# A recommender forward pass on one core: the single-row loads of three embedding tiles become gathers, and the PSUM copies move from ScalarE to VectorE

**Profiler page.** How to read it: one execution, slowest core, us unless ns; L and a number is a source line. 1 busy time by engine, 2 the same in 40 slices (tenths; PEclk the granted TensorE clock), 3 DMA queues, 4 the chain that set the end, 5 groups by cost and what they waited for, 6 DMA issues and landing times.

```text
span 132.8 us, 2281 instructions
## 1 busy us (share of the span) xinstructions
PE 116.9 (88%) x476; PEld 78.6 (59%) x476; DVE 61.8 (47%) x135; ACT 24.0 (18%) x65; POOL 93.0 (70%) x106
## 2 busy tenths in 40 slices
PE   0590269999999999999999899999999999999990
PEld 0360137666666666656575465756566668888880
DVE  1500710644561777437564737464646505244540
ACT  0310111111211221203121112121212122333541
POOL 3778778777777777777777787787787787787400
PEclk9999999999999999999999999999999999999998
DMA  2999997956579898656833623833542542521211
GB/s 30 314 316 299 243 235 226 86 147 183 156 126 139 138 209 71 59 63 63 55 67 52 54 63 47 55 66 47 47 75 41 53 74 43 51 65 47 72 27 40
DMA packets 11245, 14.07 MB, mean 106 GB/s; under 512 B 3308, under 2 KB 8015, under 8 KB 11231
## 3 DMA queue, kind: packets, MB, share of 16 engines
q0 software_dynamic: 3104, 6.36, 37.5%
q1 hardware_dynamic: 4768, 3.80, 10.2%
q10 hardware_dynamic: 3359, 3.76, 10.2%
HBM read 13.65 MB, written 0.26 MB: 105 GB/s over the span
## 4 chain that ended last, share of the span: by engine, by line
POOL 68%; issue 22%; DMA 4%; PE 2%; POOLq 1%; DVE 0%; ACT 0%
POOL emb L298 68%; DMA emb<-in_L_rec_tables,row_idx 2%; DMA first_cat<-in_r_cat_features 2%; POOLq L85 1%; PE first_layer L420 1%; PE first_layer L435 1%; PE total L443 1%; ACT y L642 0%; PE turn L411 0%; PE total L430 0%; DVE first_row L481 0%; DVE first_lim L476 0%; DVE first_neg L478 0%
## 5 line engine op out<-in xcount | busy, mean ns | idle before, releaser
L298 POOL DMA_INDIRECT emb<-in_L_rec_tables,row_idx x95 | 89.6, 943 | 29.0 <-issue 29.0
L357 PE MATMUL first_layer<-emb_t,w 128*128 128x256 f32 x184 | 49.9, 396 | 0.0
L368 PE MATMUL total<-hot,block_rows 128*128 128x512 f32 (+1 forms) x98 | 49.4, 608 | 0.0
L357 PEld LDWEIGHTS first_layer<-emb_t,w 128*128 128x128 f32 x184 | 35.8, 200 | 20.9 <-issue 17.5
L549 DVE TENSOR_TENSOR emb_sum<-turn,emb_sum 128x256 f32<-128x256 f32 x44 | 18.6, 423 | 43.1 <-ACT emb_t L620 42.8
L525 DVE TENSOR_SCALAR hot<-total,row_no 128x512 f32<-128x512 f32 x49 | 35.2, 741 | 0.0
L620 ACT COPY emb_t<-turn 128x256 f32<-128x256 f32 x46 | 17.1, 372 | 90.4 <-PE turn L343 72.7
L343 PE MATMUL turn<-ident,emb 128*128 128x128 f32 x92 | 19.3, 294 | 7.5 <-DMA emb<-in_L_rec_tables,row_idx 7.5
L343 PEld LDWEIGHTS turn<-ident,emb 128*128 128x128 f32 x92 | 12.7, 148 | 15.0 <-DMA emb<-in_L_rec_tables,row_idx 11.2
L368 PEld LDWEIGHTS total<-hot,block_rows 128*128 128x128 f32 (+1 forms) x98 | 16.3, 196 | 6.4 <-issue 6.2
L420 PE MATMUL first_layer<-late_t,w 128*128 128x128 f32 x32 | 4.9, 281 | 0.0
(11 more groups left out here) (54 smaller groups left out, 36.1 us busy)
## 6 DMA issues: line engine op xcount, KB each, us to landing
emb<-in_L_rec_tables SPq DMA_DIRECT2D x256, 0.5 KB
block_rows<-in_L_rec_tables ACTq DMA_DIRECT2D x12, 256.0 KB, 6.2
w<-in_L_rec_W SPq DMA_DIRECT2D x2, 1152.0 KB, 14.4
emb<-in_L_rec_tables ACTq DMA_DIRECT2D x128, 0.5 KB
emb<-in_L_rec_tables,row_idx POOLq DMA_INDIRECT x95, 4.8
w<-in_L_rec_W SPq DMA_DIRECT2D x1, 768.0 KB, 5.8
w<-in_L_rec_W SPq DMA_DIRECT2D x1, 256.0 KB, 3.4
pick_cat<-in_r_cat_features ACTq DMA_DIRECT2D x1, 256.0 KB, 8.3
```

Source lines behind the costliest of these rows:

```text
L298: nc.gpsimd.indirect_dma_start(emb[:, t, c, :], None, rows, bass.IndirectOffsetOnAxis(ap=index, axis=0)).then_inc(landed, 16)
L357: mm = nc.tensor.matmul(first_half(k, q), w1[:, t, chunk(k)], emb_t[:, i % SLOTS, :], start=False, stop=False, skip_group_check=True)
L368: mm = nc.tensor.matmul(pick_bank[:, :], block_rows[0:n, j, :], hot[0:n, j % PICK_RING, :], start=(j == 0), stop=(j == PER))
```

**Timings so far.**

| | before |
|---|---|
| median time of 3 runs | 134.75 us |
| the profiled execution: its time, its span | 134.57 us, 132.8 us |
| TensorE matmul busy | 116.9 us (88%) |
| GpSimd busy | 93.0 us (70%) |
| VectorE busy | 61.8 us (47%) |
| ScalarE busy | 24.0 us (18%) |
| chain that ended last, by engine | GpSimd 68%, issue 22%, DMA 4%, TensorE 2% |
| granted TensorE clock, share of full speed | 0.996 |

**Task.**

```python
emb = jax.vmap(lambda tab, idx: tab[idx])(tables, cat_features)
emb_btd = jnp.transpose(emb, (1, 0, 2))
wide_num = jax.nn.relu(numerical @ w_wide + b_wide)
linear_output = jnp.sum(emb_btd, axis=1) + wide_num
x = jnp.concatenate([numerical, emb_btd.reshape(numerical.shape[0], T * D)], axis=1)
x = jax.nn.relu(x @ W1 + b1)
x = jax.nn.relu(x @ W2 + b2)
dnn_output = x @ W3 + b3
return jax.nn.sigmoid(dnn_output + linear_output)
```

**Modification.** The single-row loads, with their registers, byte places and semaphores, are removed; GpSimd gathers all 100 tiles. Table 0 goes to the head of the order of halves, and the second gather is of table 0, so its index needs no added table offset. VectorE makes the copies of the halves, of the late tiles and of the picked table's result that ScalarE made. ScalarE issues the 13 piece loads of the picked table one after the other instead of one per half, and keeps one relu and the sigmoids.

```diff
@@ -13,10 +12,6 @@
 LATE_TABLES = (23, 24)
 LATE = len(LATE_TABLES)
 SLOTS = 6
-BY_SYNC = [(0, 2), (0, 3)]
-BY_SCALAR = [(0, 1)]
-REGS = 32
-ROWS_A_STEP = 4
 PICK_TABLE = 12
 PICK_RING = 6
 PICK_PIECE = 4
...
@@ -44,14 +38,10 @@
-    assert all(t == 0 for t, c in BY_SYNC + BY_SCALAR)
-    OTHERS = [t for t in range(1, T) if t not in LATE_TABLES and t != PICK_TABLE]
-    PARTS = [(t, q) for t in OTHERS[:-4] for q in range(2)] + [(0, 0)]
-    PARTS += [(t, q) for t in OTHERS[-4:-1] for q in range(2)] + [(0, 1)]
-    PARTS += [(t, q) for t in OTHERS[-1:] for q in range(2)]
+    OTHERS = [t for t in range(T) if t not in LATE_TABLES and t != PICK_TABLE]
+    PARTS = [(t, q) for t in OTHERS for q in range(2)]
     LAST = len(PARTS)
-    assert HALF == 2 and LAST == (BODY - 1) * 2 and PARTS[0][1] == 0 and PARTS[1][1] == 1
+    assert HALF == 2 and LAST == (BODY - 1) * 2 and PARTS[:2] == [(0, 0), (0, 1)]
     PICK_PARTS = (2, LAST - 8)
...
@@ -65,21 +55,13 @@
         lo, hi = PICK_PARTS
         return range((i - lo) * BLOCKS // (hi - lo), (i + 1 - lo) * BLOCKS // (hi - lo)) if lo <= i < hi else range(0)
-    def rows_apart(t, c):
-        return (t, c) in BY_SYNC + BY_SCALAR
-    BODY_TILES = [(0, 0)] + [tile for i in range(LAST) for tile in tiles(i) if tile != (0, 0) and not rows_apart(*tile)]
-    assert BODY_TILES[1] == (1, 0)
+    BODY_TILES = [tile for i in range(LAST) for tile in tiles(i)]
+    assert BODY_TILES[:2] == [(0, 0), (0, 2)]
     def part_of(t, c):
         return PARTS.index((t, c % 2))
-    def by_pool(i):
-        return sum(not rows_apart(t, c) for t, c in tiles(i))
     rows = tables.rearrange("t v d -> (t v) d")
-    row_bytes = tables.bitcast(U8).rearrange("t v d -> t (v d)")
     ctx = ExitStack()
     with ctx:
...
@@ -246,36 +224,17 @@
             else:
                 eng.dma_start(block_rows[0:REST, PER, :], tables[PICK_TABLE, PER * P:V, :]).then_inc(blocks_loaded[i], 16)
-        def load_places(eng, t, c, lo):
-            regs = [eng.alloc_register(f"at{c}_{lo + i}") for i in range(REGS)]
-            eng.load(regs, cat_byte[t * CH + c:t * CH + c + 1, lo:lo + REGS])
-            return regs
-        def fetch_row(eng, reg, t, c, b):
-            at = eng.snap(reg, donate=True, min_val=0, max_val=(V - 1) * ROW)
-            eng.dma_start(emb[b:b + 1, t, c, :].bitcast(U8), row_bytes[t:t + 1, bass.ds(at, ROW)]
-                          ).then_inc(fetched[t, c], 16)
         block = ctx.enter_context(nc.Block())
         @block.sync
         def _(sp):
             with nc.allow_non_contiguous_dma(reason="one index for each partition"):
                 sp.dma_start(first_cat[:, :], cat[0:1, 0:P].rearrange("a p -> p a")).then_inc(first_loaded, 16)
-                sp.dma_start(next_cat[:, :], cat[1:2, 0:P].rearrange("a p -> p a")).then_inc(next_loaded, 16)
+                sp.dma_start(next_cat[:, :], cat[0:1, 2 * P:3 * P].rearrange("a p -> p a")).then_inc(next_loaded, 16)
             for i, loaded in enumerate(w1_loaded):
                 lo, hi = W1_CUTS[i], W1_CUTS[i + 1]
                 sp.dma_start(w1[:, lo:hi, :], W1[NUM + lo * D:NUM + hi * D, :].rearrange("(t d) n -> d t n", d=D)
                              ).then_inc(loaded, 16)
-            sp.wait_ge(bytes_ready, 1)
-            for t, c in BY_SYNC:
-                for lo in range(0, P, REGS):
-                    regs = load_places(sp, t, c, lo)
-                    for i in range(REGS):
-                        fetch_row(sp, regs[i], t, c, lo + i)
-                    del regs
             for c in range(CH):
                 sp.wait_ge(y_ready, c + 1)
...
@@ -303,8 +262,8 @@
             gp.wait_ge(first_steps, 3)
             gather(0, 0, first_row[:, :], gathered[part_of(0, 0)])
-            gp.wait_ge(next_steps, 4)
-            gather(1, 0, next_row[:, :], gathered[part_of(1, 0)])
+            gp.wait_ge(next_steps, 3)
+            gather(0, 2, next_row[:, :], gathered[part_of(0, 2)])
             gp.wait_ge(rows_ready, 1)
             for t, c in BODY_TILES[2:]:
                 gather(t, c, column(t, c), gathered[part_of(t, c)])
...
@@ -333,13 +292,10 @@
                     nc.tensor.matmul(first_half(k, q), w1_num[:, chunk(k)], cols, start=True, stop=True)
             def turn_part(i):
-                if by_pool(i):
-                    pe.wait_ge(gathered[i], 16 * by_pool(i))
+                pe.wait_ge(gathered[i], 16 * HALF)
                 if i >= 2:
                     pe.wait_ge(added, i - 1)
                 for j, (t, c) in enumerate(tiles(i)):
-                    if (t, c) in fetched:
-                        pe.wait_ge(fetched[t, c], 16 * P)
                     mm = nc.tensor.transpose(turn[i % 2][:, chunk(j)], emb[:, t, c, :], ident[:, :])
                 mm.then_inc(turned, 1)
...
@@ -493,16 +449,12 @@
             dve.wait_ge(cat_steps, 2)
             nc.vector.tensor_tensor(cat_row[:, :], cat_neg[:, :], cat_lim[:, :], ALU.add).then_inc(cat_steps, 1)
             dve.wait_ge(next_steps, 2)
-            nc.vector.tensor_tensor(next_sum[:, :], next_neg[:, :], next_lim[:, :], ALU.add).then_inc(next_steps, 1)
-            dve.wait_ge(next_steps, 3)
-            nc.vector.tensor_scalar(next_row[:, :], next_sum[:, :], float(V), None, ALU.add).then_inc(next_steps, 1)
+            nc.vector.tensor_tensor(next_row[:, :], next_neg[:, :], next_lim[:, :], ALU.add).then_inc(next_steps, 1)
             dve.wait_ge(base_ready, 1)
             dve.wait_ge(index_turned, 1)
             nc.vector.tensor_tensor(row_idx[:, :], idx_bank[:, 0:T * CH], base[:, :, :].rearrange("p t c -> p (t c)"),
                                     ALU.add).then_inc(rows_ready, 1)
-            nc.vector.tensor_scalar(cat_byte[:, :], cat_row[:, :], float(ROW), None, ALU.mult).then_inc(bytes_ready, 1)
             dve.wait_ge(num_turned, 1)
             nc.vector.tensor_copy(num_t[:, :], num_bank[0:K0, :]).then_inc(num_copied, 1)
...
@@ -539,7 +491,10 @@
             for j in blocks(PICK_PARTS[0]):
                 hot_block(j)
             for i, (_, q) in enumerate(PARTS):
-                dve.wait_ge(copied, i + 1)
+                dve.wait_ge(turned, i + 1)
+                if i >= SLOTS:
+                    dve.wait_ge(used, i - SLOTS + 1)
+                nc.vector.tensor_copy(emb_t[:, i % SLOTS, :], turn[i % 2][:, 0:HW]).then_inc(copied, 1)
                 if i < 2:
                     nc.vector.tensor_copy(emb_sum[:, q, :], turn[i][:, 0:HW]).then_inc(added, 1)
                 else:
...
@@ -553,8 +508,10 @@
                 if i >= PICK_PARTS[0]:
                     for j in blocks(i + 1):
                         hot_block(j)
+                if i == PICK_PARTS[1] - 1:
+                    dve.wait_ge(hot_used, BLOCKS)
+                    nc.vector.tensor_copy(pick_t[:, :], pick_bank[:, :]).then_inc(pick_copied, 1)
                 if i == PICK_END:
-                    dve.wait_ge(pick_copied, 1)
                     dve.wait_ge(added, i + 1)
                     for q in range(2):
                         sums = emb_sum[:, q, :].rearrange("d (j p) -> d j p", j=HALF)
...
@@ -581,10 +539,10 @@
                 nc.vector.tensor_tensor(sum_chunk(c), late_turn(n), sum_chunk(c), ALU.add).then_inc(late_added, 1)
             for c in range(CH):
-                add_tile(c * LATE)
+                copy_and_add_tile(c * LATE)
                 if c >= 1:
                     relu_h1_high(c - 1)
-                add_tile(c * LATE + 1)
+                copy_and_add_tile(c * LATE + 1)
                 if 1 <= c < CH - 1:
                     relu_h2(c - 1)
             relu_h1_high(CH - 1)
...
@@ -610,27 +568,8 @@
             act.wait_ge(ident_steps, 2)
             nc.scalar.activation(table_warm[:, :], ident[0:1, 0:1], ACT.Sigmoid)
-            act.wait_ge(bytes_ready, 1)
-            places = [(t, c, b) for t, c in BY_SCALAR for b in range(P)]
-            regs = []
-            for i in range(LAST):
-                act.wait_ge(turned, i + 1)
-                if i >= SLOTS:
-                    act.wait_ge(used, i - SLOTS + 1)
-                nc.scalar.copy(emb_t[:, i % SLOTS, :], turn[i % 2][:, 0:HW]).then_inc(copied, 1)
-                if i == PICK_PARTS[1] - 1:
-                    act.wait_ge(hot_used, BLOCKS)
-                    nc.scalar.copy(pick_t[:, :], pick_bank[:, :]).then_inc(pick_copied, 1)
-                if i < PIECES:
-                    load_piece(act, i)
-                for t, c, b in places[i * ROWS_A_STEP:(i + 1) * ROWS_A_STEP]:
-                    if b % REGS == 0:
-                        regs = load_places(act, t, c, b)
-                    fetch_row(act, regs.pop(0), t, c, b)
-            def copy_tile(n):
-                act.wait_ge(late_turned, n + 1)
-                nc.scalar.copy(late_t[:, n, :], late_turn(n)).then_inc(late_copied, 1)
+            for i in range(PIECES):
+                load_piece(act, i)
             def relu_h1_low(c):
                 act.wait_ge(h1_low_done, c + 1)
...
```

(20 more changed lines are left out.)

**Predicted.** The prediction took GpSimd's gathers to bound the kernel from its fourth microsecond to the last tile's landing. It summed 134.75 + 3.75 (three gathers) - 0.1 (second gather's index) = 138.4 us, range 137.6 to 139.3.

**Effect.** The kernel now needs 3.0% more time.

The changed kernel takes 138.78 us (median of 8 runs, 138.61 to 139.36) against 134.76 us: 1.0299 times the time, 95% interval 1.0283 to 1.0315, or 4.0 us more. The prediction said 138.4 us, 137.6 to 139.3.

The account below looks back on a forecast made before the run.

Parts of the forecast that it names:

- three gathers cost 3 x 1.25 = 3.75 us: GpSimd's chain of gathers: 100 gathers for 97, each added one costing a 1.25 us step, 3.75 us in all.
- the second gather's index loses a VectorE step: Start of the gather chain: one short VectorE step fewer before the second gather, which may give back some 0.1 us.
- the single-row loads lie on no step of the chain that ended last: Loads issued by SyncE and ScalarE, off GpSimd's chain: removing them frees nothing that the end waits for.
- The rival: Between gathers: 384 single-row transfers stretch the 0.31 us gap; shrinking it 0.04 us gives 134.4 us; given little chance.
- VectorE keeps pace with the copies: Each half: VectorE's work with the copy is 2.24 us at most, under the 2.50 us in which GpSimd delivers a half.
- once the last tile has landed, the rest is TensorE's tail: Kernel's end: TensorE turns the last landed tile at once, at 126.22 us before the change, and the rest is tail.
- The tail: After the last gather: a VectorE copy replaces a ScalarE copy, put at nothing, give or take 0.3 us.

**Why the prediction was right, and where its picture was not.**

The forecast was 138.4 us, 137.6 to 139.3; measured were 138.78 us, 4.0 us more than before. The main cause of the 4.0 us is the three gathers added to GpSimd's sequence. GpSimd's gathers follow one another every 1.25 us from the fourth microsecond to the last tile, and nothing else holds them up; 100 of them end later than 97, and the program ends with GpSimd. Two runs show it from both sides. The changed kernel with the moved copies back on ScalarE and the picked table's pieces loaded one per half again, gathers kept, took 138.79 us, as slow as the change. The changed kernel with three gathers left out took 134.92 us, 1.0005 times the kernel before.

| kernel | gathers | last gather begins | last tile turned | SyncE's drain (stores landed) | GpSimd's drain ends | time |
|---|---|---|---|---|---|---|
| before | 97 | 123.60 | 126.22 | 131.6 | 132.5 | 134.76 |
| changed | 100 | 127.48 | 131.34 | 136.7 | 136.7 | 138.78 |
| changed, copies on ScalarE | 100 | 127.50 | 131.32 | 136.8 | 136.7 | 138.79 |
| changed, picked table's work later | 100 | 127.51 | 130.17 | 135.6 | 136.7 | 138.73 |
| changed, three gathers out | 97 | 124.26 | 127.83 | 133.2 | 133.2 | 134.92 |
| changed, three gathers out, the second one waiting 0.9 us | 97 | 124.48 | 128.33 | 133.7 | 133.4 | 135.51 |
| before, copies on VectorE | 97 | 123.79 | 126.60 | 132.0 | 132.7 | 134.89 |
| before, copies on VectorE, pieces in one go | 97 | 123.61 | 129.11 | 134.5 | 132.6 | 136.68 |

(Times in us: those inside the program from the profiled execution, the last column the median of the timed runs.)

**That three gathers cost 3 x 1.25 = 3.75 us: right, and slightly short.** The last gather began 127.48 - 123.60 = 3.88 us later: 3.7 us of steps and some 0.2 us by which the first gather began later in the profiled executions (3.75 against 3.57 us, when the first indices had landed). GpSimd's closing drain ended 9.18 us after the last gather began (113.46 + 23.20 - 127.48), 8.93 us in the kernel before (109.59 + 22.95 - 123.60), 0.25 us more, which the forecast did not have. 3.88 + 0.25 is the 4.1 us by which the span grew. By the ratios of the runs with 100 and 97 gathers, (1.0299 - 1.0005) x 134.8 = 4.0 us, a gather costs 1.3 us.

**That the second gather's index loses a VectorE step, which gives back some 0.1 us: wrong.** The second gather began 1.42 us after the first in both kernels (at 4.98 us before, at 5.17 us after). The first gather's longer record of 1.11 us and the gap of 0.30 us after it fill that time; the index was not waited for. This term was 0 and not -0.1.

**That the single-row loads lie on no step of the chain that ended last, so that taking them out frees nothing: right for the sum.** Taking them out, with the new order and the copies, moved nothing at 97 gathers (134.92 us). The rival, that they stretch the gap between gathers, is refuted by the step itself: from the second gather to the last, 118.6 us over 95 steps before, 122.3 us over 98 after, 1.25 us in both.

**That VectorE keeps pace with the copies: right.** With the copies on VectorE as the only difference from the kernel before, it took 1.0007 times as long (0.9991 to 1.0023). A gather's record stayed 0.94 us, so VectorE's copies did not slow GpSimd either. The Trainium skill warns on the page "SBUF — State Buffer", section "SBUF: two separate sides", that a VectorE copy in the mode that uses both read ports locks GpSimd out of writing its DMA descriptors; "VectorE: DVE Perf Modes", section "Why PSUM operands drop a tier", adds that an operand in PSUM, as every one of these copies has, cannot use that mode. The unchanged 0.94 us agree; none of the moved copies reads SBUF, so the warning itself is not tested.

**That once the last tile has landed, the rest is TensorE's tail: wrong picture, and it happened not to matter.** The kernel's end is not the last tile's transpose, products, sigmoid and store. GpSimd's own drain ends 8.9 to 9.2 us after its last gather began, and in the kernel before that was 0.9 us after SyncE's drain, which comes when the stores have landed. This is why the step that the prediction missed cost nothing. TensorE's last transpose came 3.86 us after the last gather began, not 2.62 us, because TensorE idled for gathers between 116 and 121 us and its granted clock fell to half. The three gathers did not bring that: with them left out the clock fell too, to 0.53 from 116 to 120 us. When the comparisons and products of the picked table were spread further towards the end, the clock stayed at 1.00, the last tile was turned 1.17 us sooner and the stores landed 1.1 us sooner; the time was 138.73 us, unchanged. The lateness had been hidden under GpSimd's drain. The tail was put at nothing, give or take 0.3 us, and it came out so by luck: 1.24 us more of lateness, which the forecast did not have, met a GpSimd drain that ends 1.1 us after the stores where TensorE is on time (136.7 against 135.6 us).

**What is not settled.** With VectorE's copies and the piece loads in one go, but with the single-row loads kept, the kernel took 136.68 us; with the pieces paced again, 134.89 us. Gathers issued between 36 and 60 us then landed up to 12.9 us after issue instead of 7.1 us, and TensorE fell behind. That loading the pieces in one go costs 1.8 us in the kernel with single-row loads is what the runs show. How it does so is open: the pieces had all landed by 40.4 us, and gathers issued after 48 us still took up to 12.3 us, so it is not the pieces' own traffic beside them. That it needs the single-row loads is argued from the changed kernel, which loads the pieces in one go without them, and whose gathers of the same stretch land within 4.5 us; taking them out alone was not tested. It adds nothing to the change, which at 97 gathers took the time of the kernel before.

**What to carry to other kernels.**

Where one engine issues a long, even stream of work and never waits, price a change by the items that it adds to that stream; work moved between engines that keep pace was worth nothing here. Before calling the last transpose or store the end, look at when each engine's closing drain ends: here GpSimd's ended 0.9 us after the stores had landed, and 1.1 us after them with 100 gathers and TensorE on time, so a delay of TensorE cost nothing up to that, and the 1.2 us saved there gained nothing. Issuing loads early, in one go, can be free in one kernel and cost 1.8 us in another that also loads single rows, so change it by itself.

**What the runs showed of the hardware that was not expected.**

GpSimd's drain after a stream of gathers is long and goes with the last gather: it ended 8.93 to 8.94 us after that gather began in the five traces with 97 gathers and 9.18 to 9.19 us in the three with 100, while the gathered rows had landed after 2.6 us. The drain's record begins far earlier (109.6 us of 132.5), 14.0 us ahead of the last gather's start, so its length of 22.9 us is not a cost; only its end is.

TensorE's granted clock was 0.50, the lower of its two levels (1.2 instead of 2.4 GHz), from 120 to 124 us, after a stretch in which TensorE was busy for 1.70 us out of 4 us; in the run that gave it 3.70 us of work there, the clock stayed at 1.00. Four products of one half, from the timeline of the changed kernel, at the upper and at the lower level:

```profile
115.36 1.03 PE L313 MATMUL first_layer<-emb_t,w 128*128 128x256 f32 x4
...
121.86 1.91 PE L313 MATMUL first_layer<-emb_t,w 128*128 128x256 f32 x4
```

The Trainium skill, "TensorE: Matmul & The Clock Gate", section "What's actually happening", says that the array's clock is gated to one of these two levels by how busy it has recently been; the traces agree.
